# First mixture layer: high and low up weights in one product of 352 columns, halves summed by VectorE

### What is the reference?

```python
H, E, K = 176, 16, 2
shared = jax.nn.silu(xf @ sw1[0]) @ sw2[0]
scores = jax.nn.sigmoid(xf @ gate_w.T)
...
tw, ti = jax.lax.top_k(masked, K)
tw = tw / (tw.sum(axis=-1, keepdims=True) + 1e-20)
combine = jnp.zeros((N, E)).at[jnp.arange(N)[:, None], ti].add(tw)
out = shared
for e in range(E):
    out = out + combine[:, e:e + 1] * (jax.nn.silu(xf @ w1[e]) @ w2[e])
```

### Which lines change?

The high and low up weights of the first mixture are laid side by side in one tensor. `up` then makes, for each half of the contraction, one product of the high part of x with both (2 x 176 columns), and adds the low part of x by the high weights onto the first half: four products in place of six. The two halves in the accumulation bank are added by a new VectorE step, `summed`, which writes them to a tile `TG`; `act_h` reads `TG` in place of the bank and waits for `summed`. In VectorE's turn `summed(g+1)` stands between `x_low(g+2)` and `h_low(g)`. The gelu mixture keeps its order.

```diff
-            TG = over(f"tg_{layer}", [P, 2, P], F32, base, 12288)
+            TG = over(f"tg_{layer}", [P, 2, P if gelu else HU], F32, base, 12288)
...
                     def up(g, e):
                         eng.wait_ge(xl_ready.handle, xl_ready.at(g + 1))
-                        if g >= 2:
+                        if g >= 2 and gelu:
                             eng.wait_ge(th_ready.handle, th_ready.at(g - 1))
+                        if g >= 2 and not gelu:
+                            eng.wait_ge(tg_ready.handle, tg_ready.at(g - 1))
                         to = PS[:, 2 + g % 2, 0:HU]
+                        if not gelu:
+                            for k in range(KD):
+                                pe.matmul(PS[:, 2 + g % 2, 0:2 * HU].rearrange("p (x h) -> p x h", x=2), TXH[:, g % 2, k, :],
+                                          WUB[:, :, k, bass.ds(e, 1), :].rearrange("p x o h -> p x (o h)"), start=k == 0, stop=False)
+                            for k in range(KD):
+                                ins = pe.matmul(to, TXL[:, g % 2, k, :], WUH[:, k, bass.ds(e, 1), :].rearrange("p o h -> p (o h)"), start=False, stop=k == KD - 1)
+                            ins.then_inc(up_psum.handle, 1)
+                            return
...
                     def act_h(g):
-                        eng.wait_ge(up_psum.handle, up_psum.at(g + 1))
+                        if gelu:
+                            eng.wait_ge(up_psum.handle, up_psum.at(g + 1))
+                        else:
+                            eng.wait_ge(tg_ready.handle, tg_ready.at(g + 1))
...
-                            act.activation(TH[:, g % 2, :], PS[:, 2 + g % 2, 0:HU], ACT.Silu).then_inc(th_ready.handle, 1)
+                            act.activation(TH[:, g % 2, :], TG[:, g % 2, :], ACT.Silu).then_inc(th_ready.handle, 1)
...
+                    def summed(g):
+                        eng.wait_ge(up_psum.handle, up_psum.at(g + 1))
+                        if g >= 2:
+                            eng.wait_ge(th_ready.handle, th_ready.at(g - 1))
+                        dve.tensor_reduce(TG[:, g % 2, :], PS[:, 2 + g % 2, 0:2 * HU].rearrange("p (x h) -> p h x", x=2), AX.X, ALU.add).then_inc(tg_ready.handle, 1)
...
                         if gelu and 0 <= g + 1 < NTILE:
                             gated(g + 1)
+                        if not gelu and 0 <= g + 1 < NTILE:
+                            summed(g + 1)
                         if 0 <= g < NTILE:
                             h_low(g)
...
-        W1H = sb(s, "w1_hi", [P, KD, NE + 1, H0], F32R)
-        W1L, W1_raw = sb_low(s, "w1_lo", [P, KD, NE + 1, H0])
+        W1_BOTH, w1_at = sb_base(s, "w1_both", [P, 2, KD, NE + 1, H0], F32R)
+        W1H, W1L = (W1_BOTH[:, x, :, :, :] for x in range(2))
+        W1_raw = over("w1_raw", [P, KD, NE + 1, H0], F32, w1_at, KD * (NE + 1) * H0 * 4)
```

More of the change, by code:

```diff
@@ L830, in sparse_moe @@
     def sparse_moe(s, region, layer, gelu, gate, WU_, WD_, HU, rows, halves, shared_need, first_lows, last_lows, chunks, ys, xs, bias_of=None, in_x=False):
-        (WUH, WUL), (WDH, WDL, WDB, HI_AT) = WU_, WD_
+        (WUH, WUL, WUB), (WDH, WDL, WDB, HI_AT) = WU_, WD_
         grouped = not gelu
@@ L1339, in sparse_moe @@
         counts += [(x, NTILE) for x in (x_turned, xh_ready, xl_ready, up_psum, th_ready, h_turned, hh_ready, hl_ready, y_psum, y_out)]
-        counts += [(tg_ready, NTILE if gelu else 0)]
+        counts += [(tg_ready, NTILE)]
         counts += [(gathered[i], 16 * len(range(i, NTILE, 4))) for i in range(4)]
@@ L1417, in program @@
         boundary("scan_to_silu", y_src, True, make_pe=make_y, split=(XH, XL), loads=loads, yq_at=region, more_act=weights_high)
-        sparse_moe(s, region, "silu", False, gate, (W1H, W1L), (W2H, W2L, W2_BOTH, 0), H0, HALF, 2, 3, (0, 5, 6, 1, 2, 3, 4), (7, 8, 9, 10), chunks, ys0, xs0, in_x=True)
+        sparse_moe(s, region, "silu", False, gate, (W1H, W1L, W1_BOTH), (W2H, W2L, W2_BOTH, 0), H0, HALF, 2, 3, (0, 5, 6, 1, 2, 3, 4), (7, 8, 9, 10), chunks, ys0, xs0, in_x=True)
         w_early.base += 32
@@ L2180, in program @@
                  more_act=down_high)
-        sparse_moe(s, region, "gelu", True, gate, (WUH_, WUL_), (WDH_, WDL_, WD_BOTH, 1), 2 * P, P, 1, N_UP + 1, (N_UP, N_UP + 1, N_UP + 2), (), chunks2, ys, xs,
+        sparse_moe(s, region, "gelu", True, gate, (WUH_, WUL_, None), (WDH_, WDL_, WD_BOTH, 1), 2 * P, P, 1, N_UP + 1, (N_UP, N_UP + 1, N_UP + 2), (), chunks2, ys, xs,
                    bias_of=(b1_raw, b2_raw, b1p, b2p, OH, ohs, sbias))
```

### What does the profiler show before the change?

How to read it: one execution, slowest core, us unless ns; L and a number is a source line. 1 busy time by engine, 2 the same in 40 slices (tenths; PEclk the granted TensorE clock), 3 DMA queues, 4 the chain that set the end, 5 groups by cost and what they waited for, 6 DMA issues and landing times. The chain is left out here.

```text
span 1360.3 us, 19491 instructions
## 1 busy us (share of the span) xinstructions
PE 1028.2 (76%) x5153; PEld 609.4 (45%) x5153; DVE 1000.7 (74%) x1953; ACT 723.2 (53%) x1456; POOL 425.1 (31%) x494
## 2 busy tenths in 40 slices
PE   5478878762879950538999999999999854989920
PEld 2122222221668840524545555455555342877720
DVE  4799999977867767727777877777777247757746
ACT  5766455348335533313766767667676576334422
POOL 0176666653044436230010010101100072034444
PEclk9789999995769985776999999999999875999965
DMA  2030000014014452051100000000000011014424
GB/s 78 16 74 1 0 0 0 1 55 154 6 33 138 135 180 87 1 134 29 24 16 23 15 15 23 15 23 15 15 23 17 28 46 62 1 53 140 140 93 127
DMA packets 60512, 69.37 MB, mean 51 GB/s; under 512 B 9708, under 2 KB 50274, under 8 KB 60450
## 3 DMA queue, kind: packets, MB, share of 16 engines
q1 hardware_dynamic: 51570, 47.57, 12.1%
q0 software_dynamic: 7584, 20.72, 5.2%
q10 hardware_dynamic: 1296, 0.31, 0.1%
HBM read 39.48 MB, written 20.71 MB: 44 GB/s over the span
## 5 line engine op out<-in xcount | busy, mean ns | idle before, releaser
L2015 DVE TENSOR_REDUCE mx<-PS 128x1 f32<-128x512 f32 x512 | 326.5, 684 | 117.5 <-PE PS L1893 114.9
L1992 ACT ACTIVATE probs<-PS 128x512 f32<-128x512 f32 x512 | 277.9, 603 | 132.7 <-PE PS L1902 129.3
L1902 PE MATMUL PS<-qT_max,kT 128*128 128x512 f32 x512 | 224.1, 444 | 2.9 <-ACT qT_max L1982 0.7
L1893 PE MATMUL PS<-kT,qT 128*128 128x512 f32 x512 | 197.4, 412 | 15.2 <-issue 15.0
L807 POOL TENSOR_TENSOR hC<-h,Cb 128x1024 f32<-128x1024 f32 x64 | 150.5, 2353 | 73.8 <-DVE h L784 72.4
L1902 PEld LDWEIGHTS PS<-qT_max,kT 128*128 128x128 f32 x512 | 96.1, 189 | 134.9 <-ACT probs L1992 113.2
L1913 PE MATMUL PS<-probs,v_rows 128*32 128x512 f32 x1024 | 137.2, 608 | 13.8 <-DVE o L2038 13.1
L676 PE MATMUL PS<-hC,ident 128*128 128x512 f32 x256 | 129.4, 629 | 22.3 <-POOL hC L807 21.9
L784 DVE TENSOR_TENSOR_SCAN h<-dA,PS 128x1024 f32<-128x1024 f32 x64 | 145.5, 2275 | 0.0
L1893 PEld LDWEIGHTS PS<-kT,qT 128*128 128x128 f32 x512 | 98.5, 194 | 38.5 <-issue 15.5
L1499 POOL MEMSET q_rows<- 128x32 f32 x30 | 3.8, 128 | 343.9 <-PE PS L1860 343.9
(11 more groups left out here) (376 smaller groups left out, 2036.6 us busy)
## 6 DMA issues: line engine op xcount, KB each, us to landing
kT<-k_turned SPq DMA_DIRECT2D x128, 64.0 KB, 2.0
ys_silu<-ty_silu SPq DMA_DIRECT2D x47, 128.0 KB, 1.7
ys_gelu<-ty_gelu SPq DMA_DIRECT2D x47, 128.0 KB, 1.7
w_lo_raw<-in_L_ffn_w SPq DMA_DIRECT2D x1, 2816.0 KB
w_lo_raw<-in_L_ffn_w SPq DMA_DIRECT2D x2, 1408.0 KB, 7.9
X<-in_L_attn_x SPq DMA_DIRECT2D x4, 512.0 KB, 7.8
x_silu<-X SPq DMA_DIRECT2D x1, 2048.0 KB, 7.5
xs_silu<-YN SPq DMA_DIRECT2D x1, 2048.0 KB, 7.5
```

The costliest lines, as they stand in the source:

```text
L1893: pe.matmul(PS[:, (NX * p + c) % MB, :], QT[:, p, i * P:(i + 1) * P], KT[:, p, h, :], start=True, stop=True).then_inc(s_ps.handle, 1)
L1902: pe.matmul(PS[:, SB0 + (NX * p + n) % SB, :], KT[:, p, h, k * P:(k + 1) * P], QM[:, p, :], start=True, stop=True)\
L1992: act.activation(PT[:, (TB * p + k) % PB_, h, :], PS[:, SB0 + (NX * p + n) % SB, :], ACT.Exp, scale=float(HD) ** -0.5).then_inc(p_ready.ha ...
L2015: dve.tensor_reduce(mx[:, p, c:c + 1], PS[:, (NX * p + c) % MB, :], AX.X, ALU.max).then_inc(max_done.handle, 1)
```

### How long did it take before?

| what | value |
|---|---|
| median time | 1361.09 us |
| profiled execution | 1362.12 us, span 1360.3 us |
| granted TensorE clock, mean of the span | 0.878 |
| TensorE busy, whole span | 1028.2 us (76%) |
| VectorE busy, whole span | 1000.7 us (74%) |
| ScalarE busy, whole span | 723.2 us (53%) |
| stretch 440 to 460 us, within the tiles: TensorE | 20.00 us busy of 20.00, clock 1.00 |
| the same stretch: VectorE, ScalarE, GpSimd | 14.35, 10.10 and 10.11 us busy |

### What was predicted before the run?

The prediction took TensorE, at 1.93 us a tile, to bound the kernel before, and a ring of waits at about 2.55 us the changed one. 47 x 0.62 gives 29 us: 1390 us, 8 times in 10 between 1380 and 1402.

### What happened to the run time?

The kernel now needs 1.7% more time.

The changed kernel took 1384.61 us (median of four runs, 1383.53 to 1387.48) against 1361.33 us for the kernel before: a ratio of 1.0173, 95% interval 1.0155 to 1.0191. It is slower by 23.3 us.

A forecast was written before the change was run, and what follows sets the result against it.

The forecast's parts named there:

- TensorE bounds the tiles before: In the first mixture's tiles TensorE was taken as busy all the time, at 1.93 us a tile.
- Two products less save TensorE some part of 0.23 us a tile: On TensorE, dropping the two products with the low weights was to save some part of 0.23 us a tile.
- The ring of sum, silu, high copy, low part, output sum, low part of x: Waits between VectorE and ScalarE were to close once a turn and set the pace, about 2.55 us.
- The size of a turn, 2.55 us: First mixture's tiles: starts of 2.4 us and two handovers make 2.5; the pace was put at about 2.55 us.
- the handover from copy to low part: From ScalarE's high copy to VectorE's low part: 0.38 us for the copy and about 0.05 us for handing over.
- sum and handover: VectorE's new sum was estimated at 0.5 us, with a handover of about 0.05 us.
- silu to copy: On ScalarE the high copy was taken to start 0.22 us after the silu.
- 47 turns, each longer by 0.62 us: All 47 tiles of the first mixture were to slow from 1.93 to about 2.55 us, giving 29 us.
- VectorE waits about 0.65 us a turn: VectorE was to wait about 0.65 us in each turn although its own work fills 2.0 us.
- A lower clock, allowed for in the upper bound: TensorE, no longer full, might be granted a lower clock; this was included in the upper bound, 1402 us.
- The way to the other side, 1354 us if the ring doesn't close: TensorE stays the bound, saving 0.1 to 0.2 us a tile: 1354 us; chance of a faster kernel 0.03.

### Why was the prediction right on the way and too high on the size?

The main cause: the new sum closed a ring of waits between VectorE and ScalarE (sum, silu, high copy, low part, output sum, low part of x, next sum) that takes 2.47 us in each full turn, where TensorE had paced the turns at 1.94. With ScalarE's silu and high copy in the other order, and every instruction of the change still there, the kernel took 1352.5 us instead of 1384.6, which is less than the 1363.3 of the kernel before in the same runs. The loss reached the end, as the prediction said: from the first to the last tile the kernel took 23.0 us longer, and its span grew by 23.2.

- **TensorE bounds the tiles before.** Right. It was busy for 20.00 of 20.00 us there, and with the four products alone (no sum; the high-by-low part made but not added) a tile went from 1.90 to 1.66 us and the kernel to 1349.5 us, beside 1363.3 for the kernel before in the same runs.
- **Two products less save TensorE some part of 0.23 us a tile.** Right for the products: with the four alone they took mostly 0.61 us where the six had taken 0.76, or 0.15 less. The whole tile went down by 0.24 us; most of the rest lies between the turn of x and the first up product (0.23 to 0.14 us), for a reason that stays open. The change never saw it, as TensorE then waited 0.32 us in each turn for the low part of h.
- **The ring of sum, silu, high copy, low part, output sum, low part of x.** Right, and shown twice. Turning ScalarE's order opens it, and 32 us go. Moving the sum ahead of the low part of x takes one step out of it: 2.47 became 2.13 us a turn, and the kernel took 1371.1 us.
- **The size of a turn, 2.55 us.** The first step that missed, and the larger one. The trace has 2.47. The terms added up to 2.50 and were rounded up, and the handover from copy to low part was taken as 0.38 + 0.05 where the starts are 0.39 us apart. The other terms were within 0.05 us: 0.55 for sum and handover, 0.26 for silu to copy where 0.22 was taken, 0.34, 0.60 and 0.33. That 0.22 was too low by as much as the handover was too high is luck.
- **47 turns, each longer by 0.62 us.** The second step that missed. There are 43 full turns, which took 106.0 us in place of 83.6, or 22.4 more. The three short ones at the end are there in the kernel before too (1.56, 1.23 and 0.93 us, and 2.13, 1.23 and 0.92 after) and add only 0.6. That gives the 23 us measured, where 47 x 0.62 gave 29: some 4 of the 6 us come from the size of a turn, some 2 from the count. Hence 1390 forecast against 1384.6.
- **VectorE waits about 0.65 us a turn.** 0.69 in the trace. VectorE's own work did not set the pace: with ScalarE's order turned, full and without waits, it made a turn in 1.70 us.
- **A lower clock, allowed for in the upper bound.** Not seen: with TensorE 17.29 of 20.00 us busy, the granted clock stayed at 1.00, the 2.4 GHz level.
- **The way to the other side, 1354 us if the ring doesn't close.** It did not come, as the ring closed; but it was near the price of a kernel without it, as the 1352.5 us with ScalarE's order turned show. VectorE and TensorE are both busy for 20.00 of 20.00 us there, so that TensorE alone is the bound is not shown.

After the change VectorE was busy for 14.51 of 20.00 us and had 2.02 us of rows in a turn of 2.47, so a reading by the busiest engine finds TensorE (17.29 of 20.00) or VectorE, and neither's amount of work was the limit. The Trainium skill, "Perfetto Trace Analysis", section "Identifying Performance Opportunities", advises to improve the engine with the highest occupancy first, with TensorE judged by its share of peak and its weight loads (12.55 of 20.00 us here) and not by the busy time of its matmuls, and then to look for the gaps on that engine and the semaphore that ends them. This trace bears that out: beside those weight loads VectorE is the busier engine, and its gap of 0.69 us, ended by ScalarE, led to the ring. The occupancy alone did not lead there, since the 32 us were won with no engine's work changed. The same section says that a gap which repeats can mean too few buffers; here it repeated in every turn, and went away with the buffers as they were.

### What carries over to other kernels?

Where engines run fixed orders over tiles, follow a new wait round through both engines' orders until it comes back to itself, and add up the starts: if the round takes longer than the bound so far, it is the new bound, however idle the engines look. The cure may be an order: the step that another engine waits for goes ahead of the one that now waits. Take the terms from starts, not from durations, do not round their sum up, and count the full turns and the short ones at the end apart, in both kernels.

### What did the runs show of the hardware?

In the kernel with the products alone, two products of 352 columns and two of 176 took 0.60 us from start to next start (449.90 to 450.50); in the kernel before, six of 176 took 0.76 (460.80 to 461.56), with the same 1056 columns streamed and a granted clock of 1.00 in both. The first pair took 0.41 us at 352 columns (449.90 to 450.31) and 0.31 at 176 (460.80 to 461.11): doubling the width cost 0.10 us for two products. Why the first narrow pair takes 0.31 us, where the next narrow pair takes 0.22 (461.11 to 461.33), stays open.

ScalarE's silu of the same 128x176 took 351 ns out of the tile that the sum writes and 317 ns out of the accumulation bank, the medians of 47 tiles each (kernel after, then before; min/median/max, first and last start):

```profile
L1132 ACT ACTIVATE th_silu<-tg_silu x47: 349/351/353, 401.0 to 512.6; 128x176 f32<-128x176 f32 x47
```

```profile
L1119 ACT ACTIVATE th_silu<-PS x47: 317/317/318, 402.2 to 490.5; 128x176 f32<-128x176 f32 x47
```

With the sum left out and the silu back at the bank it took 317 ns again. The Trainium skill, "Perfetto Trace Analysis", section "Optimizing Scalar/DVE Operations", gives ScalarE an overhead per instruction of about 93 ns on SBUF and 51 ns on PSUM in engine-busy time, and says that a profiled latency is about twice this; 42 ns, or 84 as profiled, is an estimate from these figures. The 34 ns measured have the same sign and are smaller.

VectorE's four steps of a turn, 2.04 us by their durations, took 1.70 us when nothing held them up: in the kernel with ScalarE's order turned, low part, output sum, low part of x and sum started 0.34, 0.60, 0.33 and 0.43 us apart.
